# Two mixtures of experts in a graph network: results stored by token through indirect stores, and a combination that reads plain runs per token

**Trace summary.** The page is one execution under the profiler, slowest core; times in us unless marked ns, Lnnn a source line. Parts: engine busy times, 40 slices in busy tenths (PEclk is TensorE's granted clock), DMA queues, the critical chain, the costliest instruction groups (busy, mean ns, idle before and its releaser), DMA issues. The chain is left out here.

```text
span 2972.6 us, 51662 instructions
## 1 busy us (share of the span) xinstructions
PE 2301.2 (77%) x14159; PEld 1762.9 (59%) x14160; DVE 1746.1 (59%) x5311; ACT 795.2 (27%) x2253; POOL 840.3 (28%) x851
## 2 busy tenths in 40 slices
PE   6777888669999999994499943688788777239994
PEld 3211333358887887884499812566566665228982
DVE  7999999853332322225633356577777765763334
ACT  0388677331111110002333321111111110233331
POOL 0000000030001000000322270777777773223216
PEclk7699999899999999995699956788988877559995
DMA  3000122234332434316222220411111146002224
GB/s 72 1 1 1 65 93 95 73 100 120 111 110 87 122 86 120 100 45 219 87 71 71 58 83 13 142 29 29 29 29 29 29 26 17 32 15 73 68 60 131
DMA packets 203709, 203.91 MB, mean 69 GB/s; under 512 B 46680, under 2 KB 178604, under 8 KB 203564
## 3 DMA queue, kind: packets, MB, share of 16 engines
q1 hardware_dynamic: 171660, 138.93, 15.3%
q0 software_dynamic: 31904, 63.15, 11.0%
HBM read 139.86 MB, written 61.63 MB: 68 GB/s over the span
## 5 line engine op out<-in xcount | busy, mean ns | idle before, releaser
L1047 PE MATMUL ps<-big 128*128 128x256 bf16 (+1 forms) x5625 | 636.1, 274 | 18.6 <-DMA big<-convs_held 18.6
L1047 PEld LDWEIGHTS ps<-big 128*128 128x128 f16 x5625 | 550.8, 98 | 93.1 <-DMA big<-convs_held 19.5
L1852 POOL DMA_INDIRECT gat_sum_msg<-gat_table,gat_sum_idx x496 | 473.9, 955 | 229.2 <-issue 148.5
L1886 PE MATMUL ps<-big,gat_sum_hot 128*128 128x260 f32 x992 | 320.0, 476 | 127.7 <-DVE big L1942 127.4
L1886 PEld LDWEIGHTS ps<-big,gat_sum_hot 128*128 128x128 f32 x992 | 215.0, 234 | 208.7 <-DVE big L1942 174.6
L1942 DVE TENSOR_TENSOR big<-big,ps 128x260 f32 x496 | 210.8, 425 | 72.3 <-issue 37.9
L800 PE MATMUL ps<-big 128*128 128x400 f16 x992 | 210.4, 338 | 35.9 <-DVE big L770 23.0
L1602 PEld LDWEIGHTS ps<-moe_experts_x_t,moe_experts_w 128*128 128x128 f32 x1920 | 226.7, 194 | 4.8 <-issue 1.8
L1602 PE MATMUL ps<-moe_experts_x_t,moe_experts_w 128*128 128x128 f32 x1920 | 227.3, 277 | 1.0 <-DVE moe_experts_x_t L1555 1.0
L1613 PE MATMUL ps<-big,moe_experts_hid_t 128*128 x960 | 217.8, 380 | 3.9 <-ACT moe_experts_hid_t L1538 3.9
L1538 ACT ACTIVATE moe_experts_hid_t<-ps,moe_b_t 128x128 f32<-128x128 f32 x480 | 137.2, 370 | 272.4 <-PE ps L1602 272.3
(11 more groups left out here) (341 smaller groups left out, 3177.6 us busy)
## 6 DMA issues: line engine op xcount, KB each, us to landing
big<-counts SPq DMA_DIRECT2D x120, 480.0 KB, 4.8
counts<-big SPq DMA_DIRECT2D x100, 200.0 KB, 1.9
big<-in_L_ffn_w SPq DMA_DIRECT2D x8, 2048.0 KB, 14.8
y_table<-moe_experts_y SPq DMA_DIRECT2D x120, 128.0 KB, 2.0
pieces<-big POOLq DMA_DIRECT2D x75, 192.0 KB, 2.6
big<-in_L_ffn_W SPq DMA_DIRECT2D x4, 2048.0 KB, 19.2
gat_sum_msg<-gat_table,gat_sum_idx POOLq DMA_INDIRECT x496, 2.4
xn_table<-moe_gate_xn SPq DMA_DIRECT2D x50, 128.0 KB, 1.7
```

What stands on the lines that cost most here:

```text
L1047: last = pe.matmul(sums[u % 2][:, 0:width], adj[:, jj % 2, w, i * P:(i + 1) * P], part[:, n % 2, q, w, 0:width], start=(w == 0 and q == 0) ...
L1852: pool.indirect_dma_start(out=msg[:, g, c, :], out_offset=None, in_=table[:, :], in_offset=bass.IndirectOffsetOnAxis(ap=idx[:, g, c:c + 1] ...
L1886: pe.matmul(sums[c], hot[:, g, c, :], val[:, g % 2, c, :], start=True, stop=True).then_inc(summed, 1)
```

**Timings so far.**

| | us |
|---|---|
| median of 3 runs | 2975.31 (2972.49 to 2977.4) |
| the profiled execution | 2974.32 |
| its span, first to last instruction | 2972.6 |

**Task.**

```
def _L0_ffn_ref(x, gate_w, gate_b, w1, b1, w2, b2, gamma, beta):
    topk_vals, topk_idx = jax.lax.top_k(x @ gate_w + gate_b, 2)
    topk_w = jax.nn.softmax(topk_vals, axis=-1)
    h = jax.nn.relu(jnp.einsum('bsh,ehf->bsef', x, w1) + b1)
    expert_out = jnp.einsum('bsef,efh->bseh', h, w2) + b2
    moe = sum of topk_w * expert_out over the two experts of the token
    y = x + moe
    (normalized over the features, times gamma, plus beta)

def _L1_ffn_ref(x, gate_w, gate_b, W1, b1, W2, b2):
    probs = jax.nn.softmax(xf @ gate_w + gate_b, axis=-1)
    top2_vals, top2_idx = jax.lax.top_k(probs, 2)
    out = sum over the two: top2_vals * (jax.nn.gelu(xf @ W1 + b1, approximate=False) @ W2 + b2)
```

**Modification.** Each chunk's result now goes straight to its tokens' rows. `y_table` gets two areas: the first 2 x 25 x 128 rows (`JUNK`) hold, for node n, its two results at rows 2n and 2n + 1; behind them every lane of every chunk has a row of its own for what belongs to no token. The sort carries 2n + j in place of n, so its list is the list of target rows, and half of each entry (a shift by one) is the node to be gathered. Three operations at the end of `dve_slots` make `moe.target` from it, one that copied the low part goes, and a second iota gives the unused lanes their rows.

In `experts`, GpSimd stores each `y` by an indirect store and takes its indices for both directions straight from the lists, so ScalarE's copies and SP's stores go. Six gathers are issued at the start, later ones one at a time ahead of each store. VectorE waits for the store that used the same buffer of `y` four chunks before; its loop and GpSimd's are written out.

In `combine`, all 25 tiles have a place in `got` (in `k.big`, where the weights lay). Their rows are read by 25 plain transfers, 128 runs of 2 KB each, in five pieces of five tiles: pieces 0, 2 and 4 issued by SP, 1 and 3 by ScalarE, all at the stage's start. The loops are written out, the copies of indices and weights go, and VectorE's three operations per tile are put in a staggered order: the addition for tile n, the first weighted row of tile n - 1, the second of tile n - 2. The output is stored as before, five tiles at a time.

The diff, cut to its core (removed lines of the longer functions can be read above):

```diff
@@ -402,9 +402,11 @@
         low = self.k.slot_low[:, 0:self.c]
         link(dve.tensor_copy(self.slot, self.slot_b))
         link(dve.tensor_scalar(low, self.slot, 255, None, ALU.bitwise_and))
-        link(dve.tensor_copy(self.local, low))
         link(dve.tensor_scalar(self.slot, self.slot, 8, None, ALU.logical_shift_right))
         link(dve.scalar_tensor_tensor(self.slot, self.slot_a, 4.0, self.slot, ALU.mult, ALU.add))
+        link(dve.scalar_tensor_tensor(self.target, low, 0.0, self.target, ALU.is_equal, ALU.mult))
+        link(dve.tensor_tensor(self.target, self.slot, self.target, ALU.add))
+        link(dve.tensor_scalar(self.slot, self.slot, 1, None, ALU.logical_shift_right))
 
...
@@ -1337,6 +1339,9 @@
             run(pe, TILES, RING, body)
 
+JUNK = 2 * TILES * P
...
-        self.pos = sb("pos", [P, TILES, 2], I32)
+        self.slot, self.target = sb("slot", [P, chunks + 8], I32), sb("target", [P, chunks], I32)
         self.owner = sb("owner", [1, chunks + 8], I32)
         self.small = ctx.enter_context(k.nc.semaphore(f"{name}_small"))
...
-            pool.iota(node, pattern=[[P, TILES], [0, 2]], base=0, channel_multiplier=1).then_inc(numbered, 1)
+            pool.iota(node, pattern=[[2 * P, TILES], [1, 2]], base=0, channel_multiplier=2).then_inc(numbered, 1)
+            pool.iota(moe.target[:], pattern=[[P, moe.c]], base=JUNK, channel_multiplier=1).then_inc(numbered, 1)
         @block.scalar
...
         @block.gpsimd
         def _(pool):
+            def fetch(n):
+                if n >= U:
+                    pool.wait_ge(flip_x, n + 1)
+                pool.indirect_dma_start(out=rows[:, n % U, :], out_offset=None, in_=xn_table[:, :],
+                                        in_offset=bass.IndirectOffsetOnAxis(ap=moe.slot[:, n:n + 1], axis=0)
+                                        ).then_inc(gathered[n % U], 16)
+            for n in range(AHEAD):
+                fetch(n)
+            for n in range(moe.c):
+                if n + AHEAD < moe.c + 2:
+                    fetch(n + AHEAD)
+                pool.wait_ge(y_ready, n + 1 + 2)
+                pool.indirect_dma_start(out=y_table[:, :],
+                                        out_offset=bass.IndirectOffsetOnAxis(ap=moe.target[:, n:n + 1], axis=0),
+                                        in_=y[:, n % Y, :], in_offset=None).then_inc(stored[n % Y], 16)
+            for r in range(Y):
+                pool.wait_ge(stored[r], 16 * (moe.c // Y))
         @block.scalar
         def _(act):
             act.sem_inc(acted, 2)
             act.wait_ge(moe.small, SMALL_LOADS)
             with act.Fori(0, turns) as i:
                 mine = owners(k, act, moe.owner, i * U, U, moe.e - 1)
                 for r in range(U):
...
             for r in range(2):
                 keep_x(0, r)
                 keep_w1(0, r, first[r])
-            with dve.Fori(0, turns) as i:
+            for i in range(turns):
                 mine = owners(k, dve, moe.owner, i * U + 2, U, moe.e - 1)
                 for pair in range(0, U, 2):
                     for r in (pair, pair + 1):
@@ -1571,7 +1564,8 @@
                         keep_x(i, r + 2)
                     for r in (pair, pair + 1):
                         dve.wait_ge(down, i * U + (r + 1 + 2))
-                        dve.wait_ge(kept, i * U + (r + 1))
+                        if i * U + r >= Y:
+                            dve.wait_ge(stored[r % Y], 16 * ((i * U + r) // Y))
                         dve.tensor_copy(y[:, r % Y, :], ps[:, 6 + r % 2, 0:D]).then_inc(y_ready, 1)
         @block.tensor
...
@@ -1624,97 +1618,104 @@
     e = moe.e
     ctx, sem, sb = phase(k, moe.name + "_combine")
     with ctx:
+        got = room(k, 0, [TILES, 2 * D])[0]
+        cw_t, part = sb("cw_t", [e, 3, P]), sb("part", [P, 3, D])
+        flipped, cw_back, biased, parted, first_added, summed = (
+            sem(n) for n in ("flipped", "cw_back", "biased", "parted", "first_added", "summed"))
+        fetched = [sem(f"fetched{j}") for j in range(RING)]
         if add_norm:
+            xn, shift, shift_ready, xn_ready = sb("xn", [P, 2, D]), sb("shift", [P, TILES]), sem("shift_ready"), sem("xn_ready")
         block = ctx.enter_context(nc.Block())
+        table = y_table[0:2 * TILES * P, :].rearrange("(t p j) d -> t p (j d)", p=P, j=2)
+        weight = moe.weight[:].rearrange("p t j -> p (t j)")
+        pieces = [range(j * RING, (j + 1) * RING) for j in range(RING)]
+        def fetch(eng, j):
+            for t in pieces[j]:
+                rows = P if t < TILES - 1 else LAST
+                eng.dma_start(got[0:rows, t, :], table[t, 0:rows, :]).then_inc(fetched[j], 16)
+        @block.sync
+        def _(sp):
+            for j in range(0, RING, 2):
+                fetch(sp, j)
...
         @block.scalar
         def _(act):
+            def normed(t):
+                if t >= 2:
+                    act.wait_ge(parted, t - 1)
+                act.activation(xn[:, t % 2, :], k.x[:, t, :], ACT.Identity, bias=shift[:, t:t + 1],
+                               scale=k.rstd[:, t:t + 1]).then_inc(xn_ready, 1)
+            for j in range(1, RING, 2):
+                fetch(act, j)
             if add_norm:
                 act.wait_ge(shift_ready, 2)
+            for t in range(TILES):
+                act.wait_ge(flipped, t + 1)
+                if t >= 3:
+                    act.wait_ge(biased, t - 2)
+                act.copy(cw_t[:, t % 3, :], ps[0:e, t % 3, 0:P]).then_inc(cw_back, 1)
+                if add_norm:
+                    normed(t)
         @block.tensor
         def _(pe):
+            def flip(t):
+                if t >= 3:
+                    pe.wait_ge(cw_back, t - 2)
+                pe.transpose(ps[0:e, t % 3, 0:P], moe.combine[:, t, :], k.ident[:]).then_inc(flipped, 1)
+            flip(0)
+            flip(1)
+            for t in range(TILES):
+                if t + 2 < TILES:
+                    flip(t + 2)
+                pe.wait_ge(cw_back, t + 1)
+                if t >= 3:
+                    pe.wait_ge(parted, t - 2)
+                pe.matmul(ps[:, 3 + t % 3, 0:D], cw_t[:, t % 3, :], moe.b2_sb[:], start=True, stop=True).then_inc(biased, 1)
         @block.vector
         def _(dve):
             if add_norm:
                 dve.tensor_tensor(shift[:], k.mean[:], k.rstd[:], ALU.mult).then_inc(shift_ready, 1)
                 dve.wait_ge(shift_ready, 1)
                 dve.tensor_scalar(shift[:], shift[:], -1.0, None, ALU.mult).then_inc(shift_ready, 1)
+            def add(t, j, to):
+                return dve.scalar_tensor_tensor(to, got[:, t, j * D:(j + 1) * D], weight[:, 2 * t + j:2 * t + j + 1],
+                                                part[:, t % 3, :], ALU.mult, ALU.add)
+            for n in range(TILES + 2):
+                if n < TILES:
                     if add_norm:
+                        dve.wait_ge(xn_ready, n + 1)
+                    dve.wait_ge(biased, n + 1)
+                    if n >= 3:
+                        dve.wait_ge(summed, n - 2)
+                    dve.tensor_tensor(part[:, n % 3, :], xn[:, n % 2, :] if add_norm else k.x[:, n, :], ps[:, 3 + n % 3, 0:D],
+                                      ALU.add).then_inc(parted, 1)
+                if 0 <= n - 1 < TILES:
+                    if (n - 1) % RING == 0:
+                        dve.wait_ge(fetched[(n - 1) // RING], 16 * RING)
+                    dve.wait_ge(parted, n)
+                    add(n - 1, 0, part[:, (n - 1) % 3, :]).then_inc(first_added, 1)
+                if n >= 2:
+                    dve.wait_ge(first_added, n - 1)
+                    add(n - 2, 1, result[:, n - 2, :]).then_inc(summed, 1)
 
 def add_scaled_norm(k, y):
```

More of the change, by code:

```diff
@@ L1511, in _ @@
         @block.gpsimd
         def _(pool):
-            with pool.Fori(0, turns) as i:
-                for r in range(U):
-                    pool.wait_ge(idx_ready, i * U + (r + 1))
-                    pool.sem_inc(issued, 1)
-                    pool.indirect_dma_start(out=rows[:, r, :], out_offset=None, in_=xn_table[:, :],
-                                            in_offset=bass.IndirectOffsetOnAxis(ap=idx[:, r:r + 1], axis=0)
-                                            ).then_inc(gathered[r], 16)
@@ L1520, in _ @@
-            for r in range(2):
-                pool.wait_ge(idx_ready, moe.c + (r + 1))
-                pool.sem_inc(issued, 1)
-                pool.indirect_dma_start(out=rows[:, r, :], out_offset=None, in_=xn_table[:, :],
-                                        in_offset=bass.IndirectOffsetOnAxis(ap=idx[:, r:r + 1], axis=0)
-                                        ).then_inc(gathered[r], 16)
+            def fetch(n):
[4 more added lines that the diff above has]
+                                        ).then_inc(gathered[n % U], 16)
@@ L1530, in _ @@
             act.wait_ge(moe.small, SMALL_LOADS)
-            act.copy(idx[:], moe.slot[:, 0:U]).then_inc(idx_ready, U)
```

(29 more changed lines are left out.)

90 lines of the change are left out of this document (13 added, 77 removed).

**Forecast.** GpSimd's queue was taken to bound the combinations, TensorE the experts. Combinations -50.6, stage's end +2.2, sort +0.9, first gather -1.6 sum to -49.1 us; 2974.3 - 49.1 = 2925 us, range 2915 to 2946.

**After the run.** Change in run time: -1.6%.

The changed kernel takes **2928.16 us** (median of 4 runs, 2926.22 to 2931.61), against 2975.38 for the kernel before (4 runs): a ratio of 0.9844, with an interval of [0.9828, 0.986]. The forecast was 2925 us, with a range of 2915 to 2946. The time falls in the range, 3 us above the forecast. The two figures agree better than the steps behind them do, and that is in part luck, as the trace shows.

A forecast was written before the change was run, and what follows sets the result against it.

The forecast's parts named there:

- The bound before: Combination before the change: GpSimd's queue sets the pace, 50 gathers x 1.29 = 64 of the 69.6 us.
- The combination: Each: 10.6 us to the first piece, then 33.3 at 1.36 a tile, 43.9 us; -50.6 us over both.
- The experts: Expert stages: two gathers and two indirect stores per pair of chunks fit beside TensorE's 7.46 us; priced at nothing.
- The rule weighed: Skill's rule: VectorE's float32 copy locks GpSimd out of descriptor writing, 620 against 3100 ns; rows showed 0.34 us.
- E: Experts: every store pays a full copy of w1, 2.4 us a store, +24 us, 2949 us; chance 0.03.
- D: Experts: GpSimd becomes the bound; at 3.0 us a store it costs 96 us, 3021 us; chance 0.06.
- The stage's end: End of each expert stage: an indirect store lands later than a plain one, +1.1 us each, +2.2 together.
- The sort: Sort: one small VectorE operation goes, three come, in a chain; +0.46 us each, +0.9 together.
- The first gather: Start of the experts: no longer waits for ScalarE's copy; -0.8 us each, -1.6 together (nothing to -2.2).
- C: Combination: another wait replaces the gathers: three dependent steps, TensorE's turns or all pieces awaited; middle 2942 us, chance 0.18.
- A: The main working: plain reads, then VectorE's pace in the combinations, experts unchanged; 2925 us, chance 0.64.
- B: Combination starts quicker: SP's first piece lands alone, 3.5 us sooner in each, 2918 us; chance 0.09.

**Why the prediction held, and where it missed, point by point.**

- **The bound before** held: GpSimd's queue. The gathers issued ahead still ran at 1.25 us each, near the 1.29 that it was worked out from.
- **The combination**: forecast 43.9 us, measured 44.49 and 45.24. Of its terms, the first piece (10.6 forecast) let the first weighted row in at 9.72 and 10.99. The pace (1.36) was 1.46. The sum is nearly right, but the path behind it, first the rows and then VectorE, was not the one that the kernel took: it was ScalarE's issues (5.97 and 6.99 us to the first product) and then TensorE. That the two paths are about as long is luck. The step failed in two places. TensorE's 1.27 was put together from transposes and products that ran in groups of their own kind; alternating they take 0.31 + 1.15. And ScalarE's ten issues, priced at 4 us and nothing, "even twice that ends before 10.6", took 5.55 and 6.62. They did end before the rows were there, but by then TensorE had lost the head start with which it would have fed VectorE. The prediction asked if they delay the first addition, not if they use up TensorE's lead. The run with one queue shows the worth: 5.2 and 5.5 us per combination. It takes away ScalarE's issues and brings the rows 3.2 us sooner at the same time, so it does not part the two; but the rows did not hold the changed kernel up. VectorE's own 1.36 was good (1.32 shown), and it is the pace only with that lead.
- **The experts** at no cost held: the copies of y take 233.4 us before and 233.5 after in the first mixture. A pair with its four transfers, from the changed kernel's timeline:

```profile
1664.85 0.97 POOL L1508 DMA_INDIRECT moe_experts_rows<-xn_table,moe_slot  x1 [0.30 <-issue]
...
1666.68 1.34 POOL L1518 DMA_INDIRECT y_table<-moe_experts_y,moe_target  x1 [0.86 <-issue]
...
1668.26 0.69 DVE L1552 COPY moe_experts_w<-big 128x1024 f32 x1 [1.09 <-PE ps L1596]
...
1668.33 1.46 POOL L1508 DMA_INDIRECT moe_experts_rows<-xn_table,moe_slot  x1 [0.30 <-PE ps L1581]
...
1671.02 0.99 POOL L1518 DMA_INDIRECT y_table<-moe_experts_y,moe_target  x1 [1.23 <-DVE moe_experts_y L1569]
```

- **The rule weighed**: in kind it holds again. The gather that starts 0.07 us after VectorE's copy of w1 takes 1.46 us, not 0.97. In size the most that an indirect store took in the changed kernel is 1.47 us, so E and the part of D that rests on 3.1 us fall; even 120 more stores cost 41 us, not the loss of everything. The Trainium skill, "SBUF — State Buffer", section "A bandwidth-pool intuition that's wrong (but worth ruling out)", has about 3100 ns for a transfer that overlaps with a copy, and says beside it that GpSimd is blocked until the copy's end and some 115 ns more. This trace fits the latter: 0.62 us of the copy were left when the gather began, and the gather took 0.49 us longer. VectorE pays a little too: its copies of w1 take 750 ns in the mean, not 694, and one that starts within a store (at 1674.24) takes 0.84 us; they run under TensorE's products, so this costs nothing here.
- **The stage's end**: +1.1 us forecast, range to +2.6; measured +3.3 and +3.5. The landing, which was to cost the 1.1, cost only 0.4 (2.4 us median against the plain store's 2.0). What was left out is GpSimd's drain at the block's end, 2.6 and 1.65 us by the run without it. No row of before showed it; there the last gather started at 2861.8, 32 us before the last copy of y, and the gap was 2.5 to 2.7. In the second mixture the last store also began 1.4 us late (2.10 us after GpSimd's last work, ended by an earlier store's landing, where the first mixture has 0.76), in the changed kernel, its repeat and every run with one store per chunk; its cause was not settled.
- **The sort** (+0.46) held at +0.5: slot cast to last operation, 1452.69 to 1454.19. **The first gather** gained 0.5, not 0.8:

```profile
1454.19 0.19 DVE L409 TENSOR_SCALAR moe_slot<-moe_slot 128x64 int32<-128x64 int32 x1
1455.61 1.05 POOL L1508 DMA_INDIRECT moe_experts_rows<-xn_table,moe_slot  x1 [4.10 <-SPq L1487]
```

  1.23 us after the sort's end at 1454.38; before, it was 1.71 us (1451.85 to 1453.56).
- **The total**: the combinations fell 2.0 us short, the gaps cost 4.6 more than forecast and the first gathers gave 0.6 less. That makes -42 in the profiled execution, not -49.1; that the medians differ by 47.2 is in good part owed to where the profiled executions lie in their spread. The forecast is nearer to the result than its working was.
- **The rivals**: C's mechanism, TensorE's turns, is what the trace shows, and the sign that the prediction had named for it, waits of VectorE for the bias in most tiles, is there (42 of 50). So A has the time and C has the mechanism. C's 1.59 a tile was the price of three dependent steps of VectorE; TensorE's turns had none of their own, and cost 1.46. B's mechanism is what one queue brought.

**What to carry to other kernels.**

A transfer whose rows are picked by an index cost GpSimd about 1.25 us for 128 rows here, however early it was issued. Move the picking to the side where that engine has room (here under the experts' products), so that the other side can read plain runs. Before dividing the loads over two queues, look at what stands behind the issues on the second: here it was the first link of the chain that set the pace. And in a chain over several engines, price two operations of TensorE in the order in which they will run, and ask who has a head start, not only who is the slowest.

**What was not expected of the hardware.**

- GpSimd's drain at the end of a block costs 1.65 to 2.6 us when indirect stores have just run. In the first mixture the last store's data had moved by 1704.6 and the next block began at 1708.1.
- ScalarE's issue of a 256 KB load takes 0.37 us at the least and 0.48 in the median, but up to 1.81, SP's 0.29, 0.44 and 1.86: ten in a row are 5.55 to 6.62 us.
- TensorE at 1.2 GHz needs 1.46 us for a small transpose and a product in two passes in turn (0.31 + 1.15), where products in a row took 0.97 each. With four transposes together VectorE's 1.12 to 1.13 us per tile could be kept up.
- An indirect store of 128 rows of 1 KB behaves as the gather does: 0.99 us on GpSimd against 0.97, landing after 2.4 us against 2.8.
